# Attention inner loop: two key chunks of scores issued side by side instead of one at a time

## The chip, the cores and the metric

The kernel runs on the 8 cores of one Trainium2 chip. The batch has 8 sequences and each core computes one of them, with the same program and no traffic between cores. The metric is the device time in microseconds (us) of the slowest core. Each core has a matrix engine (TensorE, "PE" in the profile), a vector engine (VectorE, "DVE"), an activation engine (ScalarE, "ACT"), GpSimd ("POOL") and SyncE ("SP"). Each runs its own list of instructions in order; semaphores tie them together. Matmul results land in PSUM, everything else lives in SBUF.

## What is computed

One transformer layer in parallel form on x of 2048 tokens by 1024 channels per core (reference, cut to what matters):

```python
xn = layernorm(x)
q = (xn @ wq_w.T + wq_b).reshape(B, T, H, Dh)     # H = 16 heads, Dh = 64
k = (xn @ wk_w.T + wk_b).reshape(B, T, H, Dh)
v = (xn @ wv_w.T + wv_b).reshape(B, T, H, Dh)
scores = einsum('bthd,bshd->bhts', q, k) * Dh ** -0.5      # masked where xn[:, :, 0] == 0
out = einsum('bhts,bshd->bthd', softmax(scores), v).reshape(B, T, C) @ wo_w.T + wo_b
# feed-forward: ternary weights, 8-bit activations
h = silu(depthwise_conv1d(act_quant(xn) @ weight_quant(w1).T))
return x + out + act_quant(h) @ weight_quant(w2).T
```

## The kernel before, in words

The program has four stages: layer norm and quantising of x (up to about 240 us), the projections that attention needs first and then attention itself (first scores at 310.5 us, last at 1312 us), the output projection, and the feed-forward part. The change touches only attention's TensorE loop.

**Tiling.** Heads are taken in pairs, `hp` = 0 to 7. Queries are cut into 4 blocks of 512 (`qb`), keys into 16 chunks of 128 (`kc`). One step `j` is one head pair, one query block and one key chunk: 8 x 4 x 16 = 512 steps. The 16 steps of one head pair and query block are called a block here: 32 blocks, and all 16 steps of one add into the same PSUM accumulator.

**One step.** The scores, S(j): two matmuls (L572, L575), one per head. Each uses only 64 rows of the array (`tile_position` (0,0) and (64,0)), so they run side by side, into one half of `psA` (the half is `kc % 2`). ScalarE takes the exponential of both in one instruction (L606, called exp(j) below), into one of 3 `probs` buffers. The context, C(j): two matmuls (L537, L541) of `probs` with the values `vroll`, into `psC`; the ones column in `vroll` also sums the exponentials. S(j) waits until exp(j-2) has left its half of `psA` (`p3exp`). C(j) waits for exp(j).

**The filler.** The loop also computes the projections that come next, in half pieces of 4 matmuls, called P: of q or k for the next head pair (L501, 512 columns), or of v (L513, 256 columns, every second piece with a bias matmul L520). `seg_sched` puts them at even steps. Head pairs 0 to 5 have one P at every even step (blocks 0 and 1 of a pair q and k, blocks 2 and 3 v), head pair 6 has q/k pieces at every fourth step, head pair 7 has none. So of the 256 pairs of steps (2m, 2m+1), 112 have a q/k piece, 96 a v piece and 48 none.

**The end of a block.** After C of step 15, VectorE copies the accumulators out (L672, L674) and then the sums of the exponentials (L676, `denrow`). TensorE waits for that (L551) and spreads the sums over partitions (L551, L553).

**ScalarE's other work.** Beside the exponentials it scales and rounds the feed-forward weights: L387 follows exp(j) where j % 8 is 2, L395 where j % 8 is 5, 64 times each. A DMA issue comes where j % 8 is 4.

**Order.** Everything is written out by hand: TensorE's list is what `p23_tensor` emits. Before the change it is S(j), C(j-1), P(j) for each j, with the end of a block behind C of step 15, thus behind the first scores of the next block.

Of the kernel before, what the change touches and what calls it, by code (L numbers as in the profile page):

```python
# [15 lines left out]
NT = T // 128  # L16
NCH = C // 128
NJC = DF // 128
NHP = H // 2
QB = 512  # L20
NQB = T // QB
# [12 lines left out]
def _build():  # L34
# [24 lines left out]
    def sem(name):  # L59
        if name not in semn:  # L60
            semn[name] = E(nc.semaphore(name))
            cnt[name] = 0
        return semn[name]
    def inc(name, by=1):
        sem(name); cnt[name] += by
        return cnt[name]
# [48 lines left out]
    def on(engname, fn):  # L115
        getattr(blk, engname)(fn)
# [261 lines left out]
    def qdma2(ch, eng):  # L378
        src = w1_src(ch) if ch < W1CH else w2_src(ch - W1CH)
        eng.dma_start(out=wf[:, (ch % 4) * 1024:(ch % 4 + 1) * 1024],  # L380
                      in_=src).then_inc(sem(f"ql{ch % 4}"), 16)
        inc(f"ql{ch % 4}", 16)
# [18 lines left out]
    def wq_store(q):  # L401
        for ch in range(W1CH + W2CH):
# [7 lines left out]
            else:  # L410
# [20 lines left out]
    prods = ([("q", 0, qb) for qb in range(4)] + [("k", 0, qb) for qb in range(4)]  # L431
             + [("v", 0, ti) for ti in range(NT)])
    PROLOG = len(prods)
    seg_prod = {}
    for hp in range(NHP):
# [7 lines left out]
        prods = prods + lst  # L443
    pidx = {item: i for i, item in enumerate(prods)}
    seg_sched = {}
# [14 lines left out]
    last_k = {hp: pidx[("k", hp, 3)] for hp in range(NHP)}  # L460
# [24 lines left out]
    def p23_tensor(t):  # L485
        t.wait_ge(sem("p0v"), MEFF)
        t.wait_ge(sem("p1ev"), P1EV)
        t.wait_ge(sem("p1bias"), P1BIAS)

        def prod_block(item, half=None):  # L490
            kind, a, b = item
            i = pidx[item]
            ccs = range(NCH) if half is None else range(half * 4, half * 4 + 4)
            if i >= 1 and half != 1:
                t.wait_ge(sem("pde"), i)
            if kind in ("q", "k"):
                if half != 1:
                    t.wait_ge(sem("lq" if kind == "q" else "lk"), 16 * (a + 1))
                off = 0 if kind == "q" else 1024
                for cc in ccs:  # L500
                    mm = t.matmul(psD[:, 0:512],  # L501
                                  wblk[:, off + cc * 128:off + (cc + 1) * 128],
                                  xnTv[:, cc, b * 512:(b + 1) * 512],
                                  start=(cc == 0), stop=(cc == NCH - 1))
                if half != 0:
                    mm.then_inc(sem("qkp"), 1)
                    inc("qkp")
            else:
                qv, ti = a, b
                if half != 1:  # L510
                    t.wait_ge(sem(f"lv{qv % 2}"), 16 * (qv // 2 + 1))
                for cc in ccs:
                    t.matmul(psD[:, 0:256],  # L513
                             xnTv[:, cc, ti * 128:(ti + 1) * 128],
                             wvq[:, (qv % 2) * 2048 + cc * 256:(qv % 2) * 2048 + (cc + 1) * 256],
                             start=(cc == 0), stop=False)
                if half != 0:
                    if qv == 0 and ti == 0:
                        t.wait_ge(sem("p2bv"), 16)
                    mm = t.matmul(psD[:, 0:256], onesb[0:1, 0:128],  # L520
                                  bvb[0:1, qv * 256:(qv + 1) * 256], start=False, stop=True)
                    mm.then_inc(sem("vmm"), 1)
                    inc("vmm")

        def emit_ctx(jj):
            itj, kcj = divmod(jj, NT)
            hpj = itj // NQB
            qvj = hpj // 2
            laj = 2 * (hpj % 2)
            if jj == 0:  # L530
                t.wait_ge(sem("vone"), 2)
            if kcj == 0:
                t.wait_ge(sem("p3ev2"), 3 * itj)
            t.wait_ge(sem("p3exp"), jj + 1)
            t.wait_ge(sem("pde"), pidx[("v", qvj, kcj)] + 1)
            pslot = jj % 3
            t.matmul(psC[0:65, 0:512],  # L537
                     v_v[:, qvj % 2, kcj, laj, 0:65],
                     probs[:, pslot * 1024:pslot * 1024 + 512],
                     start=(kcj == 0), stop=(kcj == NT - 1))  # L540
            mm = t.matmul(psC[0:65, 512:1024],  # L541
                          v_v[:, qvj % 2, kcj, laj + 1, 0:65],
                          probs[:, pslot * 1024 + 512:pslot * 1024 + 1024],
                          start=(kcj == 0), stop=(kcj == NT - 1))
            mm.then_inc(sem("p3pf"), 1)
            inc("p3pf")
            if kcj == NT - 1:
                t.wait_ge(sem("p3ev2"), 3 * itj + 3)
                if itj > 0:
                    t.wait_ge(sem("p3nv"), itj)  # L550
                t.matmul(psC[0:64, 1024:1536], onesr[0:1, 0:64], denrow[0:1, 0:512],  # L551
                         start=True, stop=True)
                mm = t.matmul(psC[64:128, 1024:1536], onesr[0:1, 0:64],  # L553
                              denrow[0:1, 512:1024], start=True, stop=True)
                mm.then_inc(sem("p3nb"), 1)
                inc("p3nb")

        for item in prods[:PROLOG]:
            prod_block(item)
        NJ3 = NHP * NQB * NT  # L560
        for j in range(NJ3):
            it, kc = divmod(j, NT)
            hp, qb = divmod(it, NQB)
            jl = j - hp * 64
            if jl == 0:
                t.wait_ge(sem("pde"), last_k[hp] + 1)
            pp = kc % 2
            sA = psA[:, pp * 1024:pp * 1024 + 512]
            sB = psA[:, pp * 1024 + 512:pp * 1024 + 1024]
            if j >= 2:  # L570
                t.wait_ge(sem("p3exp"), j - 1)
            t.matmul(sA, kTv[0:64, hp % 2, kc * 128:(kc + 1) * 128],  # L572
                     qTv[0:64, hp % 2, qb * 512:(qb + 1) * 512],
                     start=True, stop=True, tile_position=(0, 0))
            mm = t.matmul(sB, kTv[64:128, hp % 2, kc * 128:(kc + 1) * 128],  # L575
                          qTv[64:128, hp % 2, qb * 512:(qb + 1) * 512],
                          start=True, stop=True, tile_position=(64, 0))
            mm.then_inc(sem("p3s"), 1)
            inc("p3s")
            if j >= 1:  # L580
                emit_ctx(j - 1)
            for item, half in seg_sched[hp].get(jl, []):
                prod_block(item, half)
        emit_ctx(NJ3 - 1)
    on("tensor", p23_tensor)
    P3PF = val("p3pf")

    def p23_scalar(s):
        s.wait_ge(sem("wmv"), WSC)
        s.wait_ge(sem("p1bias"), P1BIAS)  # L590
        for ch in range(4):
            qdma2(ch, s)
        NJ3 = NHP * NQB * NT
        for j in range(NJ3):
            if j % 8 == 4:
# [21 lines left out]
    def p23_vec(v):  # L617
# [13 lines left out]
        def evac_prod(item):  # L631
            kind, a, b = item
            i = pidx[item]
            if kind == "v":
                v.wait_ge(sem("vmm"), NV[i])
                v.tensor_copy(v_v[:, a % 2, b, 0:4, 0:64],  # L636
                              psD[:, 0:256].rearrange("p (h d) -> p h d", h=4)
                              ).then_inc(sem("pde"), 1)
            else:
                v.wait_ge(sem("qkp"), NQK[i])  # L640
                dstv, bc = (qTv, bqc) if kind == "q" else (kTv, bkc)
                v.tensor_scalar(dstv[:, a % 2, b * 512:(b + 1) * 512],  # L642
                                psD[:, 0:512],
                                bc[:, a:a + 1], None, OP.add).then_inc(sem("pde"), 1)
            inc("pde")
# [10 lines left out]
        for item in prods[:PROLOG]:  # L656
            evac_prod(item)
        NJ3 = NHP * NQB * NT
        for j in range(NJ3):
            it, kc = divmod(j, NT)  # L660
# [567 lines left out]
```

## Time and profile before

| what | value |
|---|---|
| median of 3 runs | 2314.11 us (2311.7 to 2315.87) |
| profiled execution, its own time | 2312.68 us |
| span of its slowest core (core 7) | 2311.1 us |
| spans of all cores | 2294.8 to 2311.1 us |
| mean granted TensorE clock, core 7 | 0.872 of 2.4 GHz |
| PE busy | 1494.7 us (65%) |
| DVE busy | 968.2 us (42%) |
| ACT busy | 1120.9 us (49%) |
| POOL busy | 101.3 us (4%) |

The span runs from the first to the last instruction of a core. "PE busy" counts matmuls whose modelled ends overlap, so it is more than the time in which the array takes in columns. Times in a timeline row are start and length in us from the start of the span; the bracket at its end is how long the engine stood idle before, and what ended it. The granted clock is 1.00 at 2.4 GHz and 0.50 at 1.2 GHz.

### The profile page before, as it was taken

How to read it: one execution, taken by the hardware profiler on the slowest of the kernel's cores; microseconds unless marked ns; L12 is line 12 of the kernel's file. 1: busy time of each engine (PE TensorE's matmuls, PEld its weight loads, DVE VectorE, ACT ScalarE, POOL GpSimd, SP SyncE). 2: the span in 40 equal slices, each digit the busy share in tenths (PEclk: the TensorE clock that was granted, in tenths of full speed). 3: DMA queues.
4: the chain of work that ended last, by engine and by line, in shares of the span. 5: the costliest groups of instructions: out<-in, count | busy, mean ns of one | idle time of the engine just before them, and what ended most of it. 6: DMA issues, size and time to landing. Idle time of an engine off the chain costs nothing.

```text
span 2311.1 us, 24716 instructions; the slowest of 8 cores (2294.8 to 2311.1 us)
## 1 busy us (share of the span) xinstructions
PE 1494.7 (65%) x6986; PEld 557.3 (24%) x6986; DVE 968.2 (42%) x1392; ACT 1120.9 (49%) x1331; POOL 101.3 (4%) x193
## 2 busy tenths in 40 slices
PE   0111677777777777777766579665666666766766
PEld 0111322222222222222111123322222322322322
DVE  4677213333323233333232212677832872387033
ACT  3444047666667766667667500435610760265034
POOL 0000000000000000000000000111100110011000
PEclk9999879998989898888878779987888888887978
DMA  6765312221212111111111020221234224322544
GB/s 176 187 196 172 73 24 64 55 55 53 69 48 60 55 51 60 53 52 50 51 46 55 26 43 1 80 90 55 74 96 127 69 78 131 102 75 75 145 116 138
DMA packets 117955, 186.35 MB, mean 81 GB/s; under 512 B 44482, under 2 KB 77379, under 8 KB 117828
## 3 DMA queue, kind: packets, MB, share of 16 engines
q10 hardware_dynamic: 36864, 83.90, 12.1%
q0 software_dynamic: 16864, 50.35, 8.7%
q1 hardware_dynamic: 64100, 50.52, 7.4%
q8 instruction: 65, 1.06, 0.2%
q14 instruction: 62, 0.51, 0.1%
HBM read 167.95 MB, written 25.17 MB: 84 GB/s over the span
## 4 chain that ended last, share of the span: by engine, by line
PE 43%; ACT 17%; DVE 15%; DMA 11%; issue 11%; ACTq 1%; DVEq 1%; SPq 0%; POOL 0%; POOLq 0%
ACT probs L606 10%; PE psA L856 6%; DMA wf<-w_t 5%; PE psC L903 5%; PE psD L501 5%; PE psC L537 5%; PE psA L572 4%; DVE amax L1028 4%; PE psC L541 3%; PE psA L714 3%; PE psD L513 3%; DMA w2q_sb<-w2q_stage 3%; PE psC L551 2%; DVE u_sb L1047 2%; ACT wf L387 2%
## 5 line engine op out<-in xcount | busy, mean ns | idle before, releaser
L606 ACT ACTIVATE probs<-psA,bias_exp 128x1024 bf16<-128x1024 f32 x512 | 556.0, 1111 | 314.6 <-PE psA L575 308.0
L856 PE MATMUL psA<-xqT,w1q_sb 128*128 128x512 bf16 x1024 | 293.7, 438 | 156.8 <-DVE u_sb L1052 94.5
L537 PE MATMUL psC<-probs,vroll 128*65 128x512 bf16 x512 | 214.1, 418 | 167.6 <-ACT probs L606 159.6
L766 ACT ACTIVATE u_sb<-psA,cws 128x512 f32<-128x512 f32 x128 | 87.2, 681 | 263.9 <-PE psA L861 263.6
L575 PE MATMUL psA<-qroll,kroll 64*128 64x512 bf16 x512 | 214.4, 419 | 0.0
L572 PE MATMUL psA<-qroll,kroll 64*128 64x512 bf16 x512 | 214.3, 419 | 0.0
L903 PE MATMUL psC<-w2q_sb,hq 128*128 128x512 bf16 x576 | 166.9, 401 | 68.7 <-DMA w2q_sb<-w2q_stage 38.1
L541 PE MATMUL psC<-probs,vroll 128*65 128x512 bf16 x512 | 210.7, 411 | 0.0
L788 ACT ACTIVATE qscr<-qscr,meff 128x512 f32<-128x512 f32 x128 | 91.5, 715 | 228.2 <-DVE qscr L1063 213.8
L856 PEld LDWEIGHTS psA<-xqT,w1q_sb 128*128 128x128 bf16 x1024 | 101.0, 107 | 287.0 <-issue 219.3
L501 PE MATMUL psD<-xnT,wblk 128*128 128x512 bf16 x512 | 148.5, 420 | 10.8 <-DVE qroll L642 4.5
L636 DVE CAST vroll<-psD 128x256 bf16<-128x256 f32 x64 | 27.3, 427 | 261.8 <-PE psD L520 261.8
L1047 DVE SCALAR_TENSOR_TENSOR u_sb<-psA,cws,u_sb 128x512 f32<-128x512 f32 x128 | 95.8, 748 | 90.0 <-ACT u_sb L766 90.0
L537 PEld LDWEIGHTS psC<-probs,vroll 128*65 128x65 bf16 x512 | 56.9, 111 | 313.2 <-issue 313.2
L185 PE MATMUL psB<-identb_s,xqb_t 128*128 128x128 bf16 x128 | 16.2, 306 | 165.9 <-DVE xnT L247 165.9
L551 PE MATMUL psC<-denrow,onesr_s 1*64 1x512 f32 x64 | 55.6, 966 | 96.5 <-DVE denrow L676 96.5
L997 DVE TENSOR_TENSOR out_t<-xr_t,y_attn 128x512 f32<-128x512 f32 x32 | 22.0, 688 | 220.9 <-PE psD L903 192.6
L206 ACT ACTIVATE wf<-wf 128x1024 f32<-128x1024 f32 x64 | 67.6, 1056 | 90.8 <-DMA wf<-w_t 88.3
L650 DVE RECIPROCAL rtile<-psC 128x512 f32<-128x512 f32 x32 | 107.2, 3349 | 9.0 <-PE psC L553 9.0
L1028 DVE TENSOR_REDUCE amax<-h_act 128x512 f32<-128x2048 f32 x28 | 102.9, 3675 | 5.7 <-ACT h_act L777 5.7
L1063 DVE TENSOR_TENSOR qscr<-h_act,shb_sb 128x512 f32<-128x512 f32 x128 | 87.5, 684 | 38.9 <-ACT qscr L788 38.3
L513 PE MATMUL psD<-wvq,xnT 128*128 128x256 bf16 x512 | 94.0, 324 | 13.3 <-DVE vroll L636 12.2
(139 smaller groups left out, 1932.5 us busy)
## 6 DMA issues: line engine op xcount, KB each, us to landing
wf<-w_t ACTq DMA_DIRECT2D x128, 512.0 KB, 4.1
w1q_sb<-w1q_stage POOLq DMA_DIRECT2D x128, 256.0 KB, 2.8
w2q_sb<-w2q_stage SPq DMA_DIRECT2D x128, 128.0 KB, 2.2
w2q_sb<-w2q_stage ACTq DMA_DIRECT2D x128, 128.0 KB, 2.2
x_t<-x SPq DMA_DIRECT2D x16, 512.0 KB, 6.4
w1q_stage<-wqb SPq DMA_DIRECT2D x32, 256.0 KB, 2.6
w2q_stage<-wqb SPq DMA_DIRECT2D x32, 256.0 KB, 2.0
xr_t<-x POOLq DMA_DIRECT2D x32, 256.0 KB, 4.0
```

The source lines that it names most:

```text
L501: mm = t.matmul(psD[:, 0:512], wblk[:, off + cc * 128:off + (cc + 1) * 128], xnTv[:, cc, b * 512:(b + 1) * 512], start=(cc == 0), stop=(cc ...
L513: t.matmul(psD[:, 0:256], xnTv[:, cc, ti * 128:(ti + 1) * 128], wvq[:, (qv % 2) * 2048 + cc * 256:(qv % 2) * 2048 + (cc + 1) * 256], start ...
L537: t.matmul(psC[0:65, 0:512], v_v[:, qvj % 2, kcj, laj, 0:65], probs[:, pslot * 1024:pslot * 1024 + 512], start=(kcj == 0), stop=(kcj == NT ...
L541: mm = t.matmul(psC[0:65, 512:1024], v_v[:, qvj % 2, kcj, laj + 1, 0:65], probs[:, pslot * 1024 + 512:pslot * 1024 + 1024], start=(kcj == ...
L572: t.matmul(sA, kTv[0:64, hp % 2, kc * 128:(kc + 1) * 128], qTv[0:64, hp % 2, qb * 512:(qb + 1) * 512], start=True, stop=True, tile_positio ...
L575: mm = t.matmul(sB, kTv[64:128, hp % 2, kc * 128:(kc + 1) * 128], qTv[64:128, hp % 2, qb * 512:(qb + 1) * 512], start=True, stop=True, til ...
L606: s.activation(out=probs[:, pslot * 1024:(pslot + 1) * 1024], in_=psA[:, pp * 1024:(pp + 1) * 1024], func=AF.Exp, scale=0.125, bias=bias_e ...
L650: v.reciprocal(rtile[:], psC[:, 1024:1536]).then_inc(sem("p3nv"), 1); inc("p3nv")
L856: t.matmul(ps[:, 0:512], w1q_sb[:, b * 1024 + cc * 128:b * 1024 + (cc + 1) * 128], xqTv[:, cc, tb * 512:tb * 512 + 512], start=(cc == 0), ...
L903: mm = t.matmul(psm2, hq_v[:, jc, tt * 128:(tt + 1) * 128], w2q_sb[:, b2 * 512:(b2 + 1) * 512], start=(jc == 0), stop=(jc == NJC - 1))
L1028: v.reduce_max(amax2[:], hT[:, :, 4 * k:4 * k + 4], axis=AX, apply_absolute_value=True).then_inc(sem("p4fo"), 1)
L1047: v.scalar_tensor_tensor(u_sb[:, ub * 512:(ub + 1) * 512], ps[:, 1:513], cws[:, jc * 3 + 1:jc * 3 + 2], u_sb[:, ub * 512:(ub + 1) * 512], ...
```

## The change

The two matmuls of the scores move into a function, `scores(j)`, unchanged. The loop now runs over 256 pairs of steps. For the pair (j0, j0+1) TensorE gets, in this order: C(j0-2), C(j0-1), the filler pieces of both steps, then S(j0), S(j0+1). Before S(j0) it waits for `p3exp` >= j0, that is for exp(j0-1), where S(j0) used to wait for exp(j0-2). Buffers, ScalarE's list and VectorE's list stay as they are.

```diff
-        for j in range(NJ3):
+        for pm in range(NJ3 // 2):
+            j0 = 2 * pm
+            it, kc = divmod(j0, NT)
             hp, qb = divmod(it, NQB)
-            jl = j - hp * 64
-            if jl == 0:
+            jl0 = j0 - hp * 64
+            if jl0 == 0:
                 t.wait_ge(sem("pde"), last_k[hp] + 1)
-            if j >= 2:
-                t.wait_ge(sem("p3exp"), j - 1)
-            [S(j)]
-            if j >= 1:
-                emit_ctx(j - 1)
-            for item, half in seg_sched[hp].get(jl, []):
+            if j0 >= 2:
+                emit_ctx(j0 - 2)
+                emit_ctx(j0 - 1)
+            for item, half in seg_sched[hp].get(jl0, []):
                 prod_block(item, half)
+            for item, half in seg_sched[hp].get(jl0 + 1, []):
+                prod_block(item, half)
+            if j0 >= 2:
+                t.wait_ge(sem("p3exp"), j0)
+            scores(j0)
+            scores(j0 + 1)
+        emit_ctx(NJ3 - 2)
         emit_ctx(NJ3 - 1)
```

In this diff "[S(j)]" stands for the two matmuls L572 and L575, which are in `scores` afterwards (as L564 and L567).

TensorE's list inside a block of head pair 1, where q and k of head pair 2 are projected; before:

```order
L537 MATMUL psC<-probs,vroll 65x512 [waits p3exp,pde]
L541 MATMUL psC<-probs,vroll 65x512
L501 MATMUL psD<-xnT,wblk 128x512 x4
L572 MATMUL psA<-qroll,kroll 128x512 [waits p3exp]
L575 MATMUL psA<-qroll,kroll 128x512
L537 MATMUL psC<-probs,vroll 65x512 [waits p3exp,pde]
L541 MATMUL psC<-probs,vroll 65x512
L572 MATMUL psA<-qroll,kroll 128x512 [waits p3exp]
```

and in the changed kernel:

```order
L537 MATMUL psC<-probs,vroll 65x512 [waits p3exp,pde]
L541 MATMUL psC<-probs,vroll 65x512
L537 MATMUL psC<-probs,vroll 65x512 [waits p3exp,pde]
L541 MATMUL psC<-probs,vroll 65x512
L501 MATMUL psD<-xnT,wblk 128x512 x4
L564 MATMUL psA<-qroll,kroll 128x512 [waits p3exp]
L567 MATMUL psA<-qroll,kroll 128x512
L564 MATMUL psA<-qroll,kroll 128x512
L567 MATMUL psA<-qroll,kroll 128x512
```

Before, one S stood between every two C; now both C of a pair stand together, the filler behind them, and both S last.

The end of a block on TensorE, here between head pairs 1 and 2; before:

```order
L572 MATMUL psA<-qroll,kroll 128x512 [waits pde,p3exp]
L575 MATMUL psA<-qroll,kroll 128x512
L537 MATMUL psC<-probs,vroll 65x512 [waits p3exp,pde]
L541 MATMUL psC<-probs,vroll 65x512
L551 MATMUL psC<-denrow,onesr_s 64x512 [waits p3ev2,p3nv]
L553 MATMUL psC<-denrow,onesr_s 64x512
L501 MATMUL psD<-xnT,wblk 128x512 [waits pde,lq]
L501 MATMUL psD<-xnT,wblk 128x512 x3
L572 MATMUL psA<-qroll,kroll 128x512 [waits p3exp]
```

and in the changed kernel:

```order
L537 MATMUL psC<-probs,vroll 65x512 [waits p3exp,pde]
L541 MATMUL psC<-probs,vroll 65x512
L551 MATMUL psC<-denrow,onesr_s 64x512 [waits p3ev2,p3nv]
L553 MATMUL psC<-denrow,onesr_s 64x512
L501 MATMUL psD<-xnT,wblk 128x512 [waits pde,lq]
L501 MATMUL psD<-xnT,wblk 128x512 x3
L564 MATMUL psA<-qroll,kroll 128x512 [waits p3exp]
L567 MATMUL psA<-qroll,kroll 128x512
L564 MATMUL psA<-qroll,kroll 128x512
```

The first S of the next block stood ahead of the last C and of the wait at L551; it now stands behind both, and behind the filler.

## Rows read from the trace of the kernel before

**Rows 1.** The page, costliest groups: the exponential, and the first context matmul.
```profile
L606 ACT ACTIVATE probs<-psA,bias_exp 128x1024 bf16<-128x1024 f32 x512 | 556.0, 1111 | 314.6 <-PE psA L575 308.0
...
L537 PE MATMUL psC<-probs,vroll 128*65 128x512 bf16 x512 | 214.1, 418 | 167.6 <-ACT probs L606 159.6
```

**Rows 2.** Timeline, one pair with a q/k piece: start, length, engine, instruction.
```profile
703.95 0.39 PE L572 MATMUL psA<-qroll,kroll 64*128 64x512 bf16 x1
...
704.49 2.12 ACT L606 ACTIVATE probs<-psA,bias_exp 128x1024 bf16<-128x1024 f32 x2 [1.09 <-PE psA L575]
...
704.82 0.39 PE L572 MATMUL psA<-qroll,kroll 64*128 64x512 bf16 x1
...
705.86 0.38 PE L537 MATMUL psC<-probs,vroll 128*65 128x512 bf16 x1 [0.65 <-ACT probs L606]
...
706.29 1.02 PE L501 MATMUL psD<-xnT,wblk 128*128 128x512 bf16 x4
...
707.25 0.39 PE L572 MATMUL psA<-qroll,kroll 64*128 64x512 bf16 x1
```

**Rows 3.** Timeline, a v piece with its bias matmul.
```profile
889.99 0.60 PE L513 MATMUL psD<-wvq,xnT 128*128 128x256 bf16 x4
890.52 0.28 PE L520 MATMUL psD<-bvb,onesb 1*128 1x256 bf16 x1
890.73 0.39 PE L572 MATMUL psA<-qroll,kroll 64*128 64x512 bf16 x1
```

**Rows 4.** Timeline, head pair 7, steps without a filler piece.
```profile
1296.97 0.38 PE L537 MATMUL psC<-probs,vroll 128*65 128x512 bf16 x1 [0.52 <-ACT probs L606]
...
1303.62 1.23 ACT L387 ACTIVATE wf<-wf,meff,sw2c 128x1024 f32<-128x1024 f32 x1
...
1304.75 2.11 ACT L606 ACTIVATE probs<-psA,bias_exp 128x1024 bf16<-128x1024 f32 x2
...
1308.19 1.14 ACT L395 ACTIVATE wf<-wf,meffneg 128x1024 f32<-128x1024 f32 x1
1308.54 0.38 PE L537 MATMUL psC<-probs,vroll 128*65 128x512 bf16 x1 [0.52 <-ACT probs L606]
...
1309.06 0.39 PE L572 MATMUL psA<-qroll,kroll 64*128 64x512 bf16 x1
```

**Rows 5.** Timeline, the end of a block, with a q/k piece behind it.
```profile
715.79 0.38 PE L537 MATMUL psC<-probs,vroll 128*65 128x512 bf16 x1 [0.34 <-ACT probs L606]
...
719.39 1.08 PE L551 MATMUL psC<-denrow,onesr_s 1*64 1x512 f32 x1 [3.01 <-DVE denrow L676]
...
721.29 1.89 PE L501 MATMUL psD<-xnT,wblk 128*128 128x512 bf16 x4
723.11 0.60 PE L572 MATMUL psA<-qroll,kroll 64*128 64x512 bf16 x1
...
723.87 1.11 ACT L606 ACTIVATE probs<-psA,bias_exp 128x1024 bf16<-128x1024 f32 x1 [7.16 <-PE psA L575]
```

**Rows 6.** Timeline, first and last of the 32 copies that end a block.
```profile
340.98 1.22 DVE L676 COPY denrow<-psC 1x1024 f32<-1x1024 f32 x1
...
1314.19 1.22 DVE L676 COPY denrow<-psC 1x1024 f32<-1x1024 f32 x1
```

**Rows 7.** Busy time by stretch: stretch, length, each engine's busy (count), PEclk, DMA, GB/s.
```profile
860.00:874.00 14.00, 11.24 (x52) 3.53 (x50) 2.06 (x3) 11.49 (x12) 0.53 (x1) 1.00 0.16 56
1295.00:1311.00 16.00, 10.01 (x45) 2.60 (x44) 0.69 (x1) 14.64 (x15) 0.00 (x0) 1.00 0.05 17
...
717.60:724.00 6.40, 4.61 (x11) 1.04 (x12) 2.10 (x3) 0.13 (x1) 0.00 (x0) 0.50 0.19 41
1195.40:1208.70 13.30, 9.74 (x25) 1.78 (x24) 7.24 (x6) 6.41 (x7) 0.00 (x0) 0.50 0.07 23
...
1113.50:1116.50 3.00, 3.00 (x9) 0.77 (x8) 1.32 (x3) 1.65 (x2) 0.00 (x0) 0.50 0.22 84
```

More of the change, by code:

```diff
@@ L556, in emit_ctx, with scores @@
                 inc("p3nb")
-        for item in prods[:PROLOG]:
-            prod_block(item)
-        NJ3 = NHP * NQB * NT
-        for j in range(NJ3):
+        def scores(j):
             it, kc = divmod(j, NT)
             hp, qb = divmod(it, NQB)
-            jl = j - hp * 64
-            if jl == 0:
-                t.wait_ge(sem("pde"), last_k[hp] + 1)
             pp = kc % 2
@@ L579, in p23_tensor @@
             inc("p3s")
-            if j >= 1:
-                emit_ctx(j - 1)
-            for item, half in seg_sched[hp].get(jl, []):
-                prod_block(item, half)
+        for item in prods[:PROLOG]:
+            prod_block(item)
+        NJ3 = NHP * NQB * NT
+        for pm in range(NJ3 // 2):
+            j0 = 2 * pm
+            it, kc = divmod(j0, NT)
+            hp, qb = divmod(it, NQB)
+            jl0 = j0 - hp * 64
+            if jl0 == 0:
+                t.wait_ge(sem("pde"), last_k[hp] + 1)
+            if j0 >= 2:
+                emit_ctx(j0 - 2)
+                emit_ctx(j0 - 1)
+            for item, half in seg_sched[hp].get(jl0, []):
+                prod_block(item, half)
+            for item, half in seg_sched[hp].get(jl0 + 1, []):
[5 more added lines that the diff above has]
+        emit_ctx(NJ3 - 2)
         emit_ctx(NJ3 - 1)
```

## Prediction, made before the changed kernel ran

> **What bounds the kernel now.** I read the costliest groups of the page first. ScalarE's exponential is its dearest line, 556 us, and the engine stood idle 314.6 us ahead of it, 308.0 of that for the scores; TensorE stood idle 159.6 us for exponentials ahead of the first context matmul [rows 1]. Each waits for the other, so neither is full: attention runs on a loop that passes through both. The timeline shows the loop [rows 2]. With odd steps 1, 3: S(1) starts at 703.95, exp(1) at 704.49, C(1) at 705.86, P(2) at 706.29, S(3) at 707.25. The pieces are 0.54 (S to exp), 1.37 (start of exp to start of C), 0.43 (two context matmuls), 0.96 (P), together 3.30 us for two steps. Only one exponential is in it. The other, exp(2), has its scores at 704.82 and runs right behind exp(1) (the row holds both, 2.12 us), while TensorE does C(1), P and S(3). That one is free today because S(2) stands ahead of C(1) in TensorE's list.
>
> **The change, step by step.** Matmuls, exponentials and copies keep their number and size; only TensorE's order moves. Durations are from the profiled execution, 2312.68 us for a span of 2311.1; its time lies 1.4 us under the median of the runs.
>
> Step 1, the second exponential joins the loop. S(j0) now stands behind C(j0-1), which waits for exp(j0-1), so ScalarE has nothing to do from the end of exp(j0-1) until S(j0) is through. The loop is S(j0), exp(j0), exp(j0+1), C(j0+1), P, S(j0+2). exp(j0+1) starts 1.01 behind exp(j0) (2.12 less 1.11 [rows 1, 2]). A q/k pair takes 0.54 + 1.01 + 1.37 + 0.43 + 0.96 = 4.31 us instead of 3.30. With a v piece P is 0.53, and 0.21 more where the bias matmul follows [rows 3]: 3.88 and 4.09. Without a piece the way from C to the next S is 0.52 [rows 4]: 3.44. There the old loop was near ScalarE's own rate, 1296.97 to 1308.54 for four pairs, 2.89 each [rows 4].
>
> How closely S(j0+1) follows S(j0) no row shows, since two S never met. Two matmuls of one shape start 0.215 apart (half of 0.43), and a slow case is the 0.87 from 703.95 to 704.82 [rows 2], which had other work between. It is needed only 1.01 behind, so both ends cost nothing; I take 0.
>
> Step 2, ScalarE's weight work. L387 follows exp(j) with j % 8 = 2, an even step, so it now stands between the two exponentials of the loop and delays the second by 1.13 (1303.62 to 1304.75 [rows 4]), twice a block. L395, 1.14 long, follows an odd exponential. ScalarE's gap there, start to start, is 3.44 - 1.01 = 2.43 in the tightest case, and exponential and L395 need 1.01 + 1.14 = 2.15: hidden, with 0.28 left. The DMA issue falls into the same gap. If that cover went, the 64 would cost up to 1.14 each, 73 us; if it is larger than I think, nothing is gained, as I count nothing.
>
> Step 3, the end of a block. C(15) to the sum spread is 3.60, the spread 1.90, the q/k piece behind it 1.82 at the low clock, S to exp 0.76 [rows 5]. Then come both exponentials and C: 1.01 + 1.37. From C(15) to C(1) of the next block: 3.60 + 1.90 + 1.82 + 0.76 + 1.01 + 1.37 = 10.46. With a v piece, half the columns, 1.82 becomes 0.86 + 0.10 = 0.96: 9.60. Without a piece 8.64. The first S and exp of the next block used to be done inside the 3.60 us wait; they are out of that cover now.
>
> Step 4, the sum at the clock of today (low at block ends, high in between). A block is its end, 7 pairs, and 2 x 1.13:
> q/k: 10.46 + 7 x 4.31 + 2.26 = 42.89
> v: 9.60 + 7 x 3.88 + 4 x 0.21 + 2.26 = 39.86
> head pair 6 (4 pieces): 10.46 + 3 x 4.31 + 4 x 3.44 + 2.26 = 39.41
> head pair 7: 8.64 + 7 x 3.44 + 2.26 = 34.98
> From the first block's end to the last there are 11, 12, 4 and 4 of them: 471.8 + 478.3 + 157.6 + 139.9 = 1247.6 us. Today it is 1314.19 - 340.98 = 973.2 [rows 6]. That is +274; the first block adds 7 x 1.01 + 2.26 = 9. **The serial term is +284 us.**
>
> Step 5, the clock. The granted clock is 1.00 in the densest stretch, where the page has PE busy 11.24 of 14 us (80%), and still 1.00 in the sparsest steady one, 10.01 of 16 (63%) [rows 7]. It falls to 0.50 at block ends, and for 3 us inside a block of head pair 6, at 1113.5, where only every second pair has a piece. And where work is sparse it stays down: 6.4 us behind a block end with q/k pieces, 13.3 us around the end of head pair 6 [rows 7]. The changed loop spreads the same matmuls over more time. By the same column a q/k pair is busy 0.80 x 3.30 = 2.6 us, of 4.31 now: 61%. A pair without a piece has 0.63 x 2.89 = 1.8, of 3.44 and a share of L387: 49%. All kinds lie below the sparsest stretch that kept its clock, so I expect drops inside the blocks, and slow returns. At the low clock a q/k pair takes 0.76 + 1.01 + 1.37 + 0.86 + 1.82 = 5.82 (+1.51), a v pair 1.08 more and 0.21 on every second, +1.19, and one without a piece 0.76 + 1.01 + 1.37 + 0.96 = 4.10 (+0.66). The 224 pairs that follow the first of each block: 96 x 1.51 + 84 x 1.19 + 44 x 0.66 = 145 + 100 + 29 = 274 us, if all are slow. No row shows the share. Its ends are 0 (clock as today) and 1; q/k pairs lie just under the 63%, the others well under, and recovery is slow, so I take one half: **+137 us**.
>
> The Trainium skill's "TensorE: Matmul & The Clock Gate" (section "Why this matters for your kernels") puts a falling clock down to long idle gaps between bursts of matmuls. By that rule little would change, since the gap that the pair adds, from S at the start to C at 1.91, is shorter than the 3.60 at a block end; that is rival A's time. The fall at 1113.5, with no gap of that length ahead of it, speaks against relying on the rule.
>
> Sum: 284 + 137 = +421 us. 2312.7 + 421 = 2734 in the profiled execution's terms, 2735 beside the median.
>
> **Rivals.**
> A, serial loop with the clock of today: only step 4, 2314 + 284 = 2598. For it: 61% is near the 63% that kept 1.00. Against: the other two kinds are far below.
> B, clock low nearly throughout: 284 + 274 = +558, 2872. For it: the 13.3 us of slow return. Against: q/k blocks return in 6.4 us and keep a dense burst of context, piece and scores.
> C, faster: TensorE's own work is the bound, and fewer changes of array shape shorten it. P takes 0.96 for four matmuls at 0.215 (0.43 for two): 0.10 more is lost where full-height matmuls give way to the half-height S [rows 2], and 0.52 for two without a piece has the same 0.10 [rows 4]. S, C, S, C has four such changes in a pair of steps, the new order two. If the engine were never waiting, that would save 2 x 0.10 x 256 = 51 us: 2263. It decides from the point where the matmuls of a pair take longer than the loop. Against it: TensorE waits 0.65 us for an exponential in every pair already [rows 2], 159.6 us in all [rows 1], and the change adds an exponential to that wait.
> The Trainium skill's "TensorEngine Tiling (Array Packing)", section "Key Properties", says that a change of tiling mode drains the array. The trace agrees, with the 0.10; by that rule alone the time would be C's.
> D, no change: the added exponential would have to hide somewhere in TensorE's list; after C(j0-1) only P (0.96) stands ahead of S, and it needs TensorE itself. No row speaks for it: 2314.
>
> **How the numbers follow.** Forecast 0.80, A 0.10, B 0.07, C 0.02, D 0.01. The forecast's own range takes one sixth to five sixths of the pairs as slow: 284 + 46 = +330 to 284 + 228 = +512, that is 2645 to 2825. With 0.80 inside and A, B, C, D outside, that is the range. A difference of 0.2% is about what a measurement of this kernel can tell from none: faster 0.02 (C), same 0.01 (D), slower 0.97.
>
> **What the profile after would show.** Step 1: ScalarE's rows come as two exponentials and a gap of about 2.2 us in q/k pairs, and TensorE waits ahead of both C of a pair; the idle time before exponentials rises from 315 to some 700 us, exponentials busy as before (556). Step 2: L387 between two exponentials, C(j0+1) 1.13 later there. Step 3: C(15) to the next C(1) about 10.5. Step 4: block ends 43 (q/k) and 40 us (v) apart where the clock stays up. Step 5: PEclk 0.6 to 0.9 in attention's slices, the core's mean granted clock from 0.87 to about 0.79; stretches at 0.50 inside blocks, pairs of 5.8 there. The prediction is wrong if both C of a pair start within 0.5 us of each other, if a q/k pair at full clock takes 3.3, or if attention's granted clock stays near today's (then A).

## The result, and the profile after

The changed kernel takes 2779.28 us (median of 9 runs, 2772.39 to 2787.96), the kernel before 2314.0 (median of 10 runs). The ratio is 1.2007, 95% interval [1.1988, 1.2026]: 20% slower, inside the forecast range and 44 us over the forecast of 2735. The profiled execution took 2781.2 us for a span of 2779.5 on core 6, 468 us more than before.

The page first: the exponential, the two context matmuls, and the granted clock in 40 slices (attention is slices 5 to 26).

```profile
PEclk9999576676766767667656555599878887888878
...
L617 ACT ACTIVATE probs<-psA,bias_exp 128x1024 bf16<-128x1024 f32 x512 | 548.4, 1109 | 785.1 <-PE psA L567 785.1
L537 PE MATMUL psC<-probs,vroll 128*65 128x512 bf16 x512 | 258.4, 505 | 425.0 <-ACT probs L617 425.0
...
L541 PE MATMUL psC<-probs,vroll 128*65 128x512 bf16 x512 | 270.2, 528 | 0.0
```

The exponentials are as long as before, but ScalarE now idles 785.1 us for scores, 308.0 before [rows 1], and TensorE 425.0 us for exponentials instead of 159.6. Both engines wait more for each other, at once. The mean length of the same matmul rose from 418 to 505 ns. That is the clock: in the rows below this matmul takes 0.38 us in one kind of stretch and 0.60 or 0.61 in the other.

Busy time in the stretch that holds the 31 intervals between block ends: before, then the changed kernel. The columns are the stretch, its length, the busy time of PE, weight loads, DVE, ACT and POOL (each with its count), and then the granted clock (PEclk).

```profile
342.00:1310.00 968.00, 715.71 (x2950) 215.49 (x2950) 298.00 (x315) 660.28 (x618) 6.86 (x13) 0.88 0.19 53
```
```profile
358.00:1782.00 1424.00, 921.94 (x2956) 232.44 (x2956) 299.38 (x317) 659.25 (x620) 6.86 (x13) 0.66 0.13 36
```

DVE and ACT busy times are equal within 2 us. The clock fell from 0.88 to 0.66. The clock records of these two stretches hold 1.00 and 0.50 alone, so that is 24% and 68% of the time at the low level.

Timeline of the changed kernel: first a pair at full clock, then the copy row that ends the first block and the one that ends the last.

```profile
944.56 0.38 PE L537 MATMUL psC<-probs,vroll 128*65 128x512 bf16 x1 [0.41 <-ACT probs L617]
...
944.99 1.02 PE L501 MATMUL psD<-xnT,wblk 128*128 128x512 bf16 x4
...
945.95 0.39 PE L564 MATMUL psA<-qroll,kroll 64*128 64x512 bf16 x1
...
946.18 0.38 PE L564 MATMUL psA<-qroll,kroll 64*128 64x512 bf16 x1
...
947.86 0.38 PE L537 MATMUL psC<-probs,vroll 128*65 128x512 bf16 x1 [1.31 <-ACT probs L617]
...
948.90 0.38 PE L537 MATMUL psC<-probs,vroll 128*65 128x512 bf16 x1 [0.44 <-ACT probs L617]
```
```profile
357.15 1.22 DVE L687 COPY denrow<-psC 1x1024 f32<-1x1024 f32 x1
...
1782.20 1.22 DVE L687 COPY denrow<-psC 1x1024 f32<-1x1024 f32 x1
```

From C(j0-1) at 944.56 to C(j0+1) at 948.90 it is 4.34 us, 3.30 before [rows 2]; P to S is 0.96 as before, and the two C stand 1.04 apart, one exponential. The second row of scores follows the first in 0.23. Between the copies lie 1425.1 us, 973.2 before [rows 6]: +452. The first block grew by 16 us (357.15 less 340.98), and what comes after attention is the same (2779.5 - 1782.2 = 997.3, before 996.9). So the whole 468 us lie in attention, up to the last copy.

The same pair at the low clock, and with L387 (second fence, at full clock up to the exponentials):

```profile
909.47 0.61 PE L537 MATMUL psC<-probs,vroll 128*65 128x512 bf16 x1 [1.38 <-ACT probs L617]
...
910.30 1.92 PE L501 MATMUL psD<-xnT,wblk 128*128 128x512 bf16 x4
...
912.15 0.61 PE L564 MATMUL psA<-qroll,kroll 64*128 64x512 bf16 x1
...
912.91 2.12 ACT L617 ACTIVATE probs<-psA,bias_exp 128x1024 bf16<-128x1024 f32 x2 [3.69 <-PE psA L567]
...
914.28 0.60 PE L537 MATMUL psC<-probs,vroll 128*65 128x512 bf16 x1 [1.10 <-ACT probs L617]
...
915.28 0.61 PE L537 MATMUL psC<-probs,vroll 128*65 128x512 bf16 x1
```
```profile
904.04 0.38 PE L537 MATMUL psC<-probs,vroll 128*65 128x512 bf16 x1 [0.41 <-ACT probs L617]
...
905.98 1.11 ACT L617 ACTIVATE probs<-psA,bias_exp 128x1024 bf16<-128x1024 f32 x1 [2.19 <-PE psA L567]
...
906.99 1.23 ACT L387 ACTIVATE wf<-wf,meff,sw1c 128x1024 f32<-128x1024 f32 x1
...
908.12 1.10 ACT L617 ACTIVATE probs<-psA,bias_exp 128x1024 bf16<-128x1024 f32 x1
```

909.47 to 915.28 is 5.81 us, where 5.82 was worked out. P is 1.85 long instead of 0.96. In the second fence the exponentials start 2.14 apart instead of 1.01: L387 adds 1.13, and C follows at 909.47, 5.43 behind 904.04.

The end of a block in the changed kernel, to be read beside [rows 5]:

```profile
921.09 0.38 PE L537 MATMUL psC<-probs,vroll 128*65 128x512 bf16 x1 [0.41 <-ACT probs L617]
...
924.69 1.08 PE L551 MATMUL psC<-denrow,onesr_s 1*64 1x512 f32 x1 [3.01 <-DVE denrow L687]
...
926.59 1.89 PE L501 MATMUL psD<-xnT,wblk 128*128 128x512 bf16 x4
...
928.41 0.60 PE L564 MATMUL psA<-qroll,kroll 64*128 64x512 bf16 x1
...
931.54 0.61 PE L537 MATMUL psC<-probs,vroll 128*65 128x512 bf16 x1
```

From C(15) at 921.09 to C(1) of the next block at 931.54 it is 10.45 us; 10.46 was worked out. Over the 8 cores' traces the mean is 10.59 us with a q/k piece, 9.66 with a v piece (9.60 worked out) and 9.15 without a piece (8.64 worked out).

All pairs inside the blocks of the 8 cores' traces, from one C(odd) to the next, sorted by kind and by the clock in between (pairs without L387, mean us and how many; in "mixed" pairs the clock changes on the way, and their number alone is given):

| kind | worked out, full / low | at full clock | all at low clock | mixed |
|---|---|---|---|---|
| q/k | 4.31 / 5.82 | 4.31 (249) | 5.81 (54) | 273 |
| v, no bias matmul | 3.88 / 4.96 | 3.88 (37) | 4.97 (175) | 76 |
| no piece | 3.44 / 4.10 | 3.48 (15) | 4.10 (158) | 51 |

The sizes were right. How often a pair runs slow was not known: 57% of the q/k pairs, and some 90% of the other two kinds, run at the low clock in whole or in part.

The clock falls inside blocks, too. Two stretches of one block (its neighbours end at 872.42 and 923.22), in the columns of the busy rows above; between them the clock falls:

```profile
905.00:909.00 4.00, 1.63 (x9) 0.26 (x7) 0.75 (x1) 3.02 (x3) 0.00 (x0) 0.96 0.34 105
911.00:920.00 9.00, 6.89 (x19) 1.37 (x17) 0.75 (x1) 4.43 (x5) 0.53 (x1) 0.56 0.04 3
```

On the 8 cores attention has 557 falls from 1.00 to 0.50, 278 in the kernel before. Of these, 397 come more than 12 us behind C(15), so past the block end, which takes about 10; before, 56. Ahead of those 397 TensorE stood idle for at most 1.6 us at a time since C(1) of the block.

### The profile page after: what moved, and what is told of

Its sections match the earlier page's. It is cut to its first block, busy times and chain, and to the rows that moved or that the text cites. A ratio compares the mean times of both kernels' runs of the same rounds, so it can differ in the third digit from the quotient of the medians.

```text
span 2779.5 us, 24461 instructions; the slowest of 8 cores (2750.8 to 2779.5 us)
## 1 busy us (share of the span) xinstructions
PE 1708.3 (61%) x6986; PEld 575.1 (21%) x6986; DVE 968.2 (35%) x1392; ACT 1116.7 (40%) x1331; POOL 101.3 (4%) x193
## 4 chain that ended last, share of the span: by engine, by line
PE 45%; ACT 16%; DVE 14%; issue 13%; DMA 8%; ACTq 1%; DVEq 0%; SPq 0%; POOL 0%; POOLq 0%
ACT probs L617 11%; PE psC L537 7%; PE psD L501 6%; PE psA L564 5%; PE psA L867 5%; PE psC L541 5%; PE psC L914 4%; PE psD L513 4%; DVE amax L1039 3%; DMA w2q_sb<-w2q_stage 3%; ACT wf L387 3%; DMA wf<-w_t 2%; PE psA L725 2%; PE psC L551 2%; DVE u_sb L1058 2%
## 5 line engine op out<-in xcount | busy, mean ns | idle before, releaser
L617 ACT ACTIVATE probs<-psA,bias_exp 128x1024 bf16<-128x1024 f32 x512 | 548.4, 1109 | 785.1 <-PE psA L567 785.1
L537 PE MATMUL psC<-probs,vroll 128*65 128x512 bf16 x512 | 258.4, 505 | 425.0 <-ACT probs L617 425.0
L541 PE MATMUL psC<-probs,vroll 128*65 128x512 bf16 x512 | 270.2, 528 | 0.0
L567 PE MATMUL psA<-qroll,kroll 64*128 64x512 bf16 x512 | 227.7, 539 | 0.0
L564 PE MATMUL psA<-qroll,kroll 64*128 64x512 bf16 x512 | 227.4, 539 | 0.0
L501 PE MATMUL psD<-xnT,wblk 128*128 128x512 bf16 x512 | 196.8, 529 | 10.4 <-DVE qroll L653 4.5
L513 PE MATMUL psD<-wvq,xnT 128*128 128x256 bf16 x512 | 122.0, 394 | 13.3 <-DVE vroll L647 12.2
L653 DVE TENSOR_SCALAR qroll<-psD,bqc 128x512 bf16<-128x512 f32 x32 | 24.0, 750 | 283.5 <-PE psD L501 283.5
L551 PE MATMUL psC<-denrow,onesr_s 1*64 1x512 f32 x64 | 60.2, 1041 | 96.5 <-DVE denrow L687 96.5
L653 DVE TENSOR_SCALAR kroll<-psD,bkc 128x512 bf16<-128x512 f32 x32 | 24.0, 750 | 269.8 <-PE psD L501 269.8
```

The source lines that it names most:

```text
L501: mm = t.matmul(psD[:, 0:512], wblk[:, off + cc * 128:off + (cc + 1) * 128], xnTv[:, cc, b * 512:(b + 1) * 512], start=(cc == 0), stop=(cc ...
L513: t.matmul(psD[:, 0:256], xnTv[:, cc, ti * 128:(ti + 1) * 128], wvq[:, (qv % 2) * 2048 + cc * 256:(qv % 2) * 2048 + (cc + 1) * 256], start ...
L537: t.matmul(psC[0:65, 0:512], v_v[:, qvj % 2, kcj, laj, 0:65], probs[:, pslot * 1024:pslot * 1024 + 512], start=(kcj == 0), stop=(kcj == NT ...
L541: mm = t.matmul(psC[0:65, 512:1024], v_v[:, qvj % 2, kcj, laj + 1, 0:65], probs[:, pslot * 1024 + 512:pslot * 1024 + 1024], start=(kcj == ...
L564: t.matmul(sA, kTv[0:64, hp % 2, kc * 128:(kc + 1) * 128], qTv[0:64, hp % 2, qb * 512:(qb + 1) * 512], start=True, stop=True, tile_positio ...
L617: s.activation(out=probs[:, pslot * 1024:(pslot + 1) * 1024], in_=psA[:, pp * 1024:(pp + 1) * 1024], func=AF.Exp, scale=0.125, bias=bias_e ...
```

## Experiments

Each run is compared by its ratio to the kernel before, timed on the same chip with it. The changed kernel stands at 1.2007; one hundredth is 23 us.

**1. Is a part of the loss the clock?** Redundant scores fill TensorE's wait without making the loop longer. With `mark=False` the two matmuls are issued without their semaphore.

```diff
-            scores(j0 + 1)
+            scores(j0 + 1, mark=False)
+            scores(j0 + 1, mark=False)
+            scores(j0 + 1)
```

> The changed kernel with S(j0+1) issued three times into the same buffer (the same result each time), its semaphore only after the third: two redundant scores per pair of steps, in the gap in which TensorE waits for the exponentials. Theory (the loop is serial through two exponentials, and 184 of the 468 us are the lowered clock): the loop does not get longer, because exp(j0+1) is needed only 1.01 us behind exp(j0); TensorE is fuller, the clock stays up inside the blocks, q/k pairs at 4.3 nearly throughout; time near the serial sum, 2600 to 2660 us; mean granted clock from 0.76 to 0.85 or more. Rival (the clock has no such share, the loss is serial): 2779 us or, with the added matmuls, up to 70 us more; pairs of 5.8 stay.

2648.88 us, ratio 1.1426 [1.1394, 1.1459]. More matmuls, and 134 us less. From the trace of its slowest core, first the page's clock slices, then a q/k pair of the timeline (L620 is L617 in this run; S(j0+1) stands at 906.71, 906.92 and 907.14; the last is shown):

```profile
PEclk9999588898888898898988876798888878888888
```
```profile
905.09 0.38 PE L537 MATMUL psC<-probs,vroll 128*65 128x512 bf16 x1 [0.41 <-ACT probs L620]
...
906.48 0.39 PE L564 MATMUL psA<-qroll,kroll 64*128 64x512 bf16 x1
...
907.03 2.12 ACT L620 ACTIVATE probs<-psA,bias_exp 128x1024 bf16<-128x1024 f32 x2 [1.15 <-PE psA L567]
...
907.14 0.38 PE L564 MATMUL psA<-qroll,kroll 64*128 64x512 bf16 x1
...
909.39 0.38 PE L537 MATMUL psC<-probs,vroll 128*65 128x512 bf16 x1 [0.41 <-ACT probs L620]
```

The pair takes 4.30 us, as without the repeats, and the mean granted clock of the cores is 0.86 to 0.88 instead of 0.75 to 0.77. The traces show where the gain lies. Taking from every pair inside a block its length at full clock (4.30 us for q/k, 3.88 or 4.09 for v, 3.44 without a piece, and 1.13 more with L387) leaves what the low clock adds: 170 us per core in the changed kernel and 45 here. That is 125 us less, and attention as a whole is 126 us shorter. So at least 125 of the 468 us are the clock, and it fell because TensorE did too little inside the blocks. Whether it is the matmuls or the shorter waits between them that hold the clock up, this run does not separate: the repeats change both. The serial loop stays.

**2. Half the dose.** S(j0+1) twice.

> The changed kernel with S(j0+1) issued twice, half the dose of the run with three. Theory (TensorE's fullness inside the blocks decides the share of low clock): between the two, nearer to three since v pairs profit first: 2670 to 2740, low-clock share of attention between 0.3 and 0.67. Rival (redundant scores act by something else): no order by dose.

2726.8 us, ratio 1.1766 [1.1712, 1.1821]; mean clock 0.80. It lies between 1.2007 and 1.1426 in order, as fullness as cause asks, but nearer to the changed kernel, where nearer to the run with three was expected: 56 of the 134 us. The low clock's share of attention is 0.52 to 0.54 on the 8 cores, against 0.64 to 0.68 in the changed kernel and 0.23 to 0.25 in the run with three, where cores 0 to 3 spend another 0.03 to 0.09 of it at a granted clock of 0.81.

**3. The filler's place.**

```diff
+            scores(j0)
+            scores(j0 + 1)
             for item, half in seg_sched[hp].get(jl0, []):
                 prod_block(item, half)
             for item, half in seg_sched[hp].get(jl0 + 1, []):
                 prod_block(item, half)
-            if j0 >= 2:
-                t.wait_ge(sem("p3exp"), j0)
-            scores(j0)
-            scores(j0 + 1)
```

(the wait moves up with the scores)

> The changed kernel with the filler pieces put behind S(j0+1) instead of ahead of S(j0). Theory (the filler is in the loop, 0.86 us for q/k and 0.43 to 0.64 for v): the filler disappears into the wait for exp(j0); every pair takes 3.44 us at full clock and about 4.1 to 4.4 at the low one; a block end 8.64. All blocks then take about 35.0: 31 x 35.0 - 973 + 9 = +121 at the clock of before, 2435; with some low clock 2440 to 2530. Rival (TensorE's own work or the array's change of shape bounds the pair): little changes, 2700 or more.

2478.05 us, ratio 1.07 [1.0663, 1.0736], 302 us under the changed kernel. Its timeline, a q/k pair:

```profile
763.51 0.38 PE L537 MATMUL psC<-probs,vroll 128*65 128x512 bf16 x1 [1.54 <-ACT probs L617]
...
764.03 0.39 PE L564 MATMUL psA<-qroll,kroll 64*128 64x512 bf16 x1
...
764.26 0.38 PE L564 MATMUL psA<-qroll,kroll 64*128 64x512 bf16 x1
...
764.57 1.04 PE L501 MATMUL psD<-xnT,wblk 128*128 128x512 bf16 x4
...
765.94 0.38 PE L537 MATMUL psC<-probs,vroll 128*65 128x512 bf16 x1 [0.34 <-ACT probs L617]
...
766.95 0.38 PE L537 MATMUL psC<-probs,vroll 128*65 128x512 bf16 x1 [0.41 <-ACT probs L617]
```

3.44 us, as expected, and TensorE still waits 0.34 behind the piece: P is hidden. Two thirds of the loss was thus not the pairing itself but that P stood between the wait and the scores, with what that did to the clock (0.84 here). By the traces, per core: 130 us are P's length in the pairs at full clock, 41 are block ends, and the time that the low clock adds to pairs falls from 170 to 48.

**4. ScalarE's weight rounding.**

```diff
-            if j % 8 == 2 and j // 8 < NW:
+            if j % 8 == 3 and j // 8 < NW:
                 wq_act1(s, j // 8)
```

> The changed kernel with ScalarE's first weight rounding (L387) behind exp(j) with j % 8 = 3 instead of 2, so behind an odd exponential. Theory (behind an even one it stands between the two exponentials of the loop): 64 x 1.13 = 72 us less, 2707 us (2690 to 2725). Rival (ScalarE has idle time enough anyway): within 10 us of 2779.

2650.53 us, ratio 1.1432 [1.1404, 1.146]: 133 us less, where 72 were expected, and below the expected range. The 72 are seen directly, since q/k pairs at full clock that had 5.43 with L387 now have 4.30. The mean clock rose from 0.76 to 0.80 at the same time, and the time that the low clock adds to pairs fell from 170 to 116 us. The 54 and the 72 make 126 of the 133. Whether L387's place costs more by itself is what the next run asks.

**5. Both: clock kept up, L387 moved.**

> S(j0+1) three times (clock kept up, 2649 us) and L387 behind an odd exponential together. Moving L387 alone gave 130 us where 72 were worked out; the mean clock rose from 0.76 to 0.80 with it. Theory (72 serial, the rest clock): with the clock already up only the serial part is left, 2649 - 72 = 2577 (2560 to 2595). Rival (L387's place costs 130 us by itself): 2520.

2548.83 us, ratio 1.0991 [1.0927, 1.1055]: 0.0435 under experiment 1, 101 us, with an interval of about 17 us either way. It lies between the two expectations and outside the range of the first. The reason is that the clock was not yet fully up in experiment 1: the low clock's share of attention fell again, from 0.23 to 0.25 there to 0.18 or 0.19 here, on all 8 cores, and not one fall is left more than 12 us behind C(15), of 168 in experiment 1. (On cores 4 to 7 another 0.27 to 0.32 of attention stands at a granted clock of 0.81.) What the clock adds to pairs went from 45 to 20 us; 25 and 72 are 97 of the 101. So L387's place costs its own 72 us, and what experiment 4 gained beyond them is the clock.

**6. Block ends in the old order.**

```diff
             if j0 >= 2:
                 emit_ctx(j0 - 2)
+                if kc == 0:
+                    t.wait_ge(sem("p3exp"), j0 - 1)
+                    scores(j0)
                 emit_ctx(j0 - 1)
```

(where this S(j0) is issued early, the one behind the filler is left out)

> The changed kernel with the old order at block ends only: the first S of the next block stands again ahead of the last C of a block and of the wait for its sums (31 places). Theory (that S and its exponential used to be hidden in the wait): C(15) to C(1) of the next block from about 10.05 to 8.6 us, 31 x 1.4 = 44 us less, 2735 us (2720 to 2755). Rival (block ends cost nothing extra): 2779, within 10.

2755.57 us, ratio 1.1878 [1.1849, 1.1907]: 30 us less, not 44, and at the edge of the expected range. C(15) to C(1), over all cores and block ends, went from a mean of 10.04 to 8.99 us, so 33 us for 31 of them: the mechanism holds, the size was put too high. What the low clock adds to pairs rose from 170 to 182 us in this run, so attention itself is only 22 us shorter in the mean of the cores.

**7. The pair order at its best.** Experiments 3 and 4 together.

> Scores in pairs, filler behind them and L387 behind an odd exponential: what is left of the pair order when its two avoidable costs are out. Theory: 2478 - 72 - a little clock = 2385 (2370 to 2410), still over the kernel before, since two exponentials stay in the loop (3.44 against 3.30 and 2.87). Rival (the costs overlap): 2440 or more.

2385.75 us, ratio 1.0286 [1.0233, 1.0338], as expected. Of what is left over the kernel before (66 us), the block ends have nothing: 269 us per core against 270. The pairs inside blocks have 796 against 725, 25 of it at the low clock. Every kind of pair takes 3.44 at full clock, which is the loop with the second exponential in it.

**8. The lesson turned on the kernel before.** The old order, with the filler ahead of the context.

```diff
+            for item, half in seg_sched[hp].get(jl, []):
+                prod_block(item, half)
             if j >= 1:
                 emit_ctx(j - 1)
-            for item, half in seg_sched[hp].get(jl, []):
-                prod_block(item, half)
```

> The kernel before (one step at a time), with only the filler piece moved ahead of C(j-1): S(j), P(j), C(j-1). Theory (what costs is whatever stands between the wait for an exponential and the next scores): P leaves the loop, which becomes 1.37 + 0.52 + 0.54 = 2.43 us for two steps; TensorE's own work is about 2.6 with a q/k piece and ScalarE's about 2.6 with the weights, so pairs of 2.6 instead of 3.30 (q/k) and 2.9 to 3.1 (v), and the piece behind a block end (1.82 or 0.96) goes too. Blocks about 27 instead of 32.8 and 30.4: 128 us less, 2190 us (2160 to 2220), faster than both kernels. Rival (TensorE's changes of array shape, four per pair as before plus one, bound it): 2300 or more.

2240.87 us, ratio 0.9659 [0.961, 0.9709]: faster than both kernels, but 51 us behind the sum and outside its range. A piece in its timeline (L606 is the exponential, L572 S, as in the kernel before):

```profile
704.39 0.39 PE L572 MATMUL psA<-qroll,kroll 64*128 64x512 bf16 x1
...
704.72 1.04 PE L501 MATMUL psD<-xnT,wblk 128*128 128x512 bf16 x4
...
705.59 0.38 PE L537 MATMUL psC<-probs,vroll 128*65 128x512 bf16 x1
...
706.12 0.39 PE L572 MATMUL psA<-qroll,kroll 64*128 64x512 bf16 x1
...
710.65 1.14 ACT L395 ACTIVATE wf<-wf,meffneg 128x1024 f32<-128x1024 f32 x1
...
711.69 2.11 ACT L606 ACTIVATE probs<-psA,bias_exp 128x1024 bf16<-128x1024 f32 x2
...
713.07 0.38 PE L537 MATMUL psC<-probs,vroll 128*65 128x512 bf16 x1 [0.86 <-ACT probs L606]
```

The context at 705.59 starts without a wait: there TensorE sets the pace. But where L395 runs, the exponential behind it and the context behind that are late (0.86 us). Over all pairs without L387 the means are 2.88 (q/k), 2.66 and 3.26 (v, without and with the bias matmul), where 2.6 was assumed for all. A likely reason is that the slack that used to hide ScalarE's weight work is what P's removal has used up; no run took L395 out to show it.

**9. More scores into a block end.** Experiment 8, with L551 and L553 behind the second S of the next block.

> The kernel before with the filler ahead of C(j-1), and at block ends the spreading of the sums (L551, L553) moved behind the second S of the next block, so that two S and two exponentials run inside the wait for VectorE's copies instead of one. Theory (scores put behind that wait cost a block end their own way through ScalarE; the changed kernel, with none ahead, lost 1.0 to 1.4 us there): 1 us less per block end than with the filler moved alone, 31 us, ratio to the kernel before 0.953 (0.945 to 0.960), against 0.966. Rival (the copies and the spread alone set a block end): 0.966, no change.

2234.77 us, ratio 0.9631 [0.958, 0.9681]. The time can't be told from experiment 8's, and the expected 0.953 was not reached. C(15) to C(1) fell from a mean of 8.15 to 7.5 us, 20 us in all where 31 were expected, so the part of it that concerns block ends is seen. Attention is 9 us shorter in the mean of the cores; how much reaches the end stays open.

The runs on the changed kernel side by side, from the traces of all cores (attention from the first S to the last C; the last column is the time above the pairs' full-clock length, which in experiments 3 and 7 is 3.44 us for every kind):

| run | ratio | low clock's share of attention | added to pairs by the clock, us per core |
|---|---|---|---|
| changed kernel | 1.2007 | 0.64 to 0.68 | 170 |
| 1, S(j0+1) three times | 1.1426 | 0.23 to 0.25 | 45 |
| 2, twice | 1.1766 | 0.52 to 0.54 | 130 |
| 3, filler behind the scores | 1.07 | 0.37 to 0.39 | 48 |
| 4, L387 moved | 1.1432 | 0.50 to 0.53 | 116 |
| 5, 1 and 4 together | 1.0991 | 0.18 to 0.19 | 20 |
| 6, block ends in the old order | 1.1878 | 0.61 to 0.65 | 182 |
| 7, 3 and 4 together | 1.0286 | 0.25 to 0.27 | 25 |

## Why the prediction was right

Point by point, by its own steps:

- **Step 1, the second exponential in the loop: right, and to size.** 4.31, 3.88 and 3.44 us were worked out from rows of a kernel that never ran the order, and 4.31, 3.88 and 3.48 were measured. The reason is that each piece (S to exp, exp to C, C to P, P to S) passes unchanged into the new chain; only their order is new. The unknown distance of two S was 0.23 and cost nothing. Experiments 3 and 7 show the parts of this step: P's place, and what stays with P out of it.
- **Step 2: right in size** (1.13 per L387). What was missed is that it also empties TensorE and pulls the clock down: experiment 4 gained 133 us, 54 of them by the clock. L395 was hidden, as said: in pairs at full clock it shows with less than 0.1 us.
- **Step 3: right for block ends with a q/k or v piece** (means 10.59 and 9.66 against 10.46 and 9.60), 0.5 us short for those without one (9.15 against 8.64).
- **Step 4: right.** With the pair sizes as measured, its 284 us stand, and the rest of the 468 is 184. The traces show that rest by themselves: what the low clock adds to pairs is 181 us on core 6, the core of the span.
- **Step 5: right in kind, the term mis-sized.** One half of the pairs was put at the low clock, 137 us; that half was a choice, since no row showed the share. Measured against the same full amount of 274 us it is 184, two thirds. The 47 us too few in this step are the gap between forecast and result in the profiled executions, and it is the wide range of this share, one sixth to five sixths, that made the forecast range hold. The sign to look at was in [rows 7]: where work was sparsest the low clock lasted twice as long, and v pairs and pairs without a piece are sparser yet after the change. Those ran slow in 175 and 158 cases, at full clock in 37 and 15, while q/k pairs kept it in 249 of 576. In the mean of the cores q/k pairs lost 69 of their 145 us, v pairs 78 of 100, pairs without a piece 24 of 29. So one half was right for q/k pairs, and a share by kind would have been nearer than one half for all.
- **The signs named beforehand:** two exponentials and a gap, waits ahead of both C, and pairs of 5.8 us came. The idle time before exponentials is 785 us (700 said), the granted clock in attention's slices 0.5 to 0.7 (0.6 to 0.9 said), its mean on core 6 0.76 (0.79 said): each off to the same side, that of the low clock.
- **Rival A** (clock as today) fails by 181 us; **B** (low throughout) by 93; **D** (no change) by 465. Experiments 1 and 2 show that A's assumption, not its sum, was wrong.
- **Rival C** had a true observation: array shapes change less often, S follows S in 0.23. It decides nothing while TensorE waits 425 us in all for exponentials.
- **The clock rule** of the Trainium skill's "TensorE: Matmul & The Clock Gate", section "Why this matters for your kernels", was doubted, rightly. In pairs at full clock without L387 TensorE's wait ahead of a context is 1.31 us, against 3.01 at a block end, yet 397 of the 557 falls came deep inside blocks, with no idle time over 1.6 us ahead of them in the block. Here long gaps alone do not describe the falls. How much TensorE does does so in order: with two doses of redundant scores, and with L387 out of the way, there were fewer.

## What to carry to other kernels

In a loop that passes through two engines, write down which instructions stand between "the wait for the other engine ends" and "the other engine gets its next work". Each of them costs its length once per round, and what is moved out of that stretch into the wait costs nothing as long as the wait has room for it: that one rule gave 302 us in the changed kernel, the clock's part included, and 79 us in the kernel before, where the room ran out and 128 had been expected. Batching like with like (two scores together) saves at most 0.2 us per pair (an estimate, two changes of shape at 0.10) on the engine that was waiting anyway and puts a whole instruction of the other engine into the round. And when a change makes TensorE emptier, price the serial part at today's clock, then again at the low clock, kind by kind.

## What the runs showed of the hardware

- Adding matmuls made the kernel faster: 2 x 256 redundant scores (two matmuls each) took the changed kernel from ratio 1.2007 to 1.1426, the mean granted clock from 0.76 to 0.87.
- One and the same pair of steps is 4.31 us at the one clock and 5.81 at the other, though at full clock two thirds of it, 2.92 us, pass between the start of S and the start of C, with ScalarE and the hand-overs.
- Two half-height score groups that follow each other start 0.23 us apart, near the 0.215 of two matmuls of one shape. Where the array changes between full and half height 0.10 us is lost: P to S is 0.96 for four matmuls of 0.215.
- The clock fell to 0.50 with TensorE never idle for more than 1.6 us at a time: 397 falls in the changed kernel's attention. With S(j0+1) three times and L387 moved there was none more than 12 us behind a block's last context.
- With all 8 cores busy a third granted clock, 0.81, shows on the four cores of one die at a time in the traces of experiments 1, 5, 7 and 9 (for 0.27 to 0.32 of attention on cores 4 to 7 in experiment 5), and in the traces of neither the kernel before nor the changed one.
